# Scans and drives in pairs, loops written out, and the attention maps carried as eight rows through DRAM to GpSimd

**Trace summary.** One profiled execution on the slowest core, in us unless ns is written; L12 is line 12 of the kernel. 1 busy time (PEld: TensorE's weight loads), 2 busy tenths in 40 slices (PEclk: granted clock), 3 DMA queues, 4 the chain that ended last, 5 costly groups with the idle time before them and its releaser, 6 DMA issues. The chain is left out here.

```text
span 4159.5 us, 49327 instructions
## 1 busy us (share of the span) xinstructions
PE 3808.2 (92%) x8924; PEld 1590.0 (38%) x8924; DVE 3872.5 (93%) x5306; ACT 2908.2 (70%) x4401; POOL 3142.3 (76%) x1446
## 2 busy tenths in 40 slices
PE   5999999689999999998999999999999999999998
PEld 2444444233333333333333333333333333333333
DVE  5787887489999999999999999999999999999998
ACT  3353434277777777777777777777777777777775
POOL 0000000089999999999999999999999999999998
PEclk9999999899999999999999999999999999999999
DMA  2020201188888888888888888888878888888886
GB/s 77 0 73 21 73 0 63 57 351 326 344 343 338 346 329 354 332 340 352 312 354 335 339 339 326 341 348 343 345 309 346 342 340 344 328 343 342 343 332 251
DMA packets 199055, 1156.59 MB, mean 278 GB/s; under 512 B 30000, under 2 KB 30800, under 8 KB 67664
## 3 DMA queue, kind: packets, MB, share of 16 engines
q1 hardware_dynamic: 198736, 1153.31, 71.0%
HBM read 1118.87 MB, written 34.34 MB: 277 GB/s over the span
## 5 line engine op out<-in xcount | busy, mean ns | idle before, releaser
L1385 POOL TENSOR_TENSOR read<-state,bc_all 128x1024 f32<-128x1024 f32 x1024 | 2401.8, 2362 | 183.7 <-DVE state L1443 170.5
L1443 DVE TENSOR_TENSOR_SCAN state<-decays,p_drive 128x512 f32<-128x512 f32 x2048 | 2427.7, 1205 | 40.2 <-POOL read L1385 19.3
L1171 PE MATMUL p_y<-read,ident 128*128 128x512 f32 x4096 | 1985.8, 619 | 28.1 <-POOL read L1385 14.7
L1320 ACT ACTIVATE decays<-dt,wa 128x496 f32<-128x496 f32 x2048 | 1322.4, 698 | 19.4 <-issue 17.0
L1171 PEld LDWEIGHTS p_y<-read,ident 128*128 128x128 f32 x4096 | 790.8, 198 | 1064.0 <-issue 946.3
L1432 DVE TENSOR_TENSOR p_drive<-bc_all,p_dtx 128x512 f32<-128x512 f32 x1536 | 1036.3, 675 | 0.0
L1392 POOL TENSOR_TENSOR dtx<-dt,xconv 128x512 f32<-128x512 f32 x128 | 163.3, 1276 | 798.1 <-ACT dt L1267 798.1
L1402 POOL TENSOR_TENSOR pool_drive<-dtx,bc_all 128x1024 f32<-128x1024 f32 x256 | 603.4, 2357 | 1.6 <-DMA bc_all<-bc_scratch 1.6
L1328 ACT COPY p_drive<-pool_drive 128x1024 f32<-128x1024 f32 x256 | 259.7, 1014 | 328.0 <-POOL pool_drive L1402 328.0
L1167 PE MATMUL p_y<-xconv,d_diag 128*128 128x512 f32 x256 | 168.8, 746 | 207.0 <-DVE gated L1451 207.0
L1267 ACT COPY dt<-p_b 128x512 f32<-128x512 f32 x128 | 74.9, 585 | 300.4 <-PE p_b L1162 300.4
(11 more groups left out here) (165 smaller groups left out, 3186.5 us busy)
## 6 DMA issues: line engine op xcount, KB each, us to landing
bc_all<-bc_scratch SPq DMA_DIRECT2D x1024, 1024.0 KB, 7.4
norm_rows<-xn SPq DMA_DIRECT2D x32, 280.0 KB, 2.9
norm_in<-norm_rows SPq DMA_DIRECT2D x64, 140.0 KB, 6.1
norm_in<-norm_rows SPq DMA_DIRECT2D x64, 139.8 KB, 7.7
fresh<-in_x SPq DMA_DIRECT2D x32, 256.0 KB, 3.4
x<-in_x SPq DMA_DIRECT2D x32, 256.0 KB, 3.7
mid_x<-x SPq DMA_DIRECT2D x32, 256.0 KB, 2.7
resid<-mid_x SPq DMA_DIRECT2D x32, 256.0 KB, 7.9
```

What stands on the lines that cost most here:

```text
L1171: nc.tensor.matmul(p_y[:], ident[:], read[:, s % DEEP, :], start=False, stop=(s == N - 1)).then_inc(y_added, 1)
L1320: nc.scalar.activation(decays[s % DEEP][:].rearrange("p (q t) -> p q t", t=SIDE)[:, :, 1:], dt[b][:, :, 1:], ACT.Exp, scale=wa[m][:, s:s + ...
L1385: nc.gpsimd.tensor_tensor(read[:, s % DEEP:s % DEEP + 2, :], state[:, s % DEEP:s % DEEP + 2, :], bc_all[:, s:s + 2, 1, :], ALU.mult).then_ ...
L1443: nc.vector.tensor_tensor_scan(state[:, s % DEEP, :], decays[s % DEEP][:], p_drive[:, s % 4, :], 0.0, ALU.mult, ALU.add).then_inc(scan_don ...
```

**Starting point.**

| what | value |
|---|---|
| time, median of 3 | 4160.57 us (4159.19 to 4161.43) |
| profiled execution, its time and its span | 4161.57 us, 4159.5 us |
| busy over the span: TensorE, VectorE, ScalarE, GpSimd | 3808.2, 3872.5, 2908.2, 3142.3 us |
| 310 to 520 us (stage 1), 210 us: TensorE, VectorE, ScalarE, GpSimd | 207.72, 164.18, 90.35, 0.00 us |
| scans, 128 x 512, 2048 of them | 2427.7 us, 1205 ns each |
| GpSimd read products, 128 x 1024, 1024 of them | 2401.8 us, 2362 ns each |
| drives of VectorE, 128 x 512, 1536 of them | 1036.3 us, 675 ns each |
| map product with the image on VectorE, 88 between 100 and 800 us | 58.9 us, 686 ns each |
| DMA, 2000 to 2256 us (stage 2) | 0.86 of the engines' time, 339 GB/s |

**Reference program.**

```python
for t in range(3):                                   # stage 1, x of 32 x 32 x 64
    k = (x @ Wk); v = (x @ Wv)                       # 2 heads of 16
    attn = softmax(q . k / sqrt(16))                 # over the 1024 pixels
    logits = pooled(attn, v) @ Wmlp                  # 4 experts, top 2 kept, weights wsel
    attn_map = attn.mean(over heads)
    x_mod = x * (1.0 + attn_map * S * softplus(alpha))
    x = sum_e wsel[e] * (conv3x3(x_mod, We[e]) + be[e])
...
def step(h, inp):                                    # stage 2, 128 channels x 16 states
    dA = jnp.exp(dt_t[:, :, None] * A)
    h = dA * h + dt_t[:, :, None] * B_t[:, None, :] * u_t[:, :, None]
    y = jnp.einsum('bes,bs->be', h, C_t)
```

**Modification.** In stage 2 the scans and the drives of VectorE are made for two states at once (1024 elements an instruction), the order of the slot is written for pairs, and the projections run two units ahead instead of one, so that two stand ahead of unit 0. Loops of both stages are written out. In stage 1 one product makes eight rows (four images, two parities) of all maps, ScalarE adds 1 and copies them, SyncE stores them in DRAM and loads them broadcast to 64 partitions each, and GpSimd multiplies them with the images; the fourth convolution bank is new, and the last group norms stand elsewhere among the last convolutions.

```diff
--- before.py
+++ after.py
                     place(pick[:], 1.0, -off, [[-16, 4], [-1, EXPERTS]], n + 1)
-                    place(spread[:].rearrange("p a (h c) -> p a h c", h=2), 1.0, -off, [[-16, 4], [-8, 2], [0, 64]], n + 2)
...
         scrap = sb("scrap", [R, PIX])
-        mod_w = sb("mod_w", [R, TEAM, 128])
+        mod_w = sb("mod_w", [R, 128])
+        map_rows = sb("map_rows", [2 * TEAM, PIX])
+        map_all = sb("map_all", [128, TEAM, PIX])
...
         p_route = ctx.enter_context(nc.psum_tensor("p_route", [128, 512], f32))
-        p_conv = [ctx.enter_context(nc.psum_tensor(f"p_conv{n}", [128, 512], f32)) for n in range(3)]
-        p_modul = [ctx.enter_context(nc.psum_tensor(f"p_modul{b}", [128, 512], f32)) for b in two]
+        p_conv = [ctx.enter_context(nc.psum_tensor(f"p_conv{a}", [128, 512], f32)) for a in team]
+        p_modul = ctx.enter_context(nc.psum_tensor("p_modul", [128, 512], f32))
...
-            for k in range(PHASES - 1):
-                slot(0, k, False, True)
-            with eng.Fori(0, BODIES - 1) as i:
-                slot(i, PHASES - 1, True, True)
-                for k in range(PHASES - 1):
-                    slot(i + 1, k, True, True)
-            slot(BODIES - 1, PHASES - 1, True, False)
+            for i in range(BODIES):
+                for k in range(PHASES):
...
-            def turn(body):
-                for g in two:
-                    store(body, g)
-                    sp.wait_ge(stored[g], 32 * TEAM * body + 32 * TEAM)
-                    fetch(body + 1, g)
+            def spread_map(P):
+                sp.wait_ge(map_ready, P + 1)
+                sp.dma_start(map_scratch[:], map_rows[:]).then_inc(map_stored, 16)
+                ge(sp, padded_ready, 4 * P)
+                sp.wait_ge(map_stored, 16 * P + 16)
+                for h in two:
+                    rows = map_scratch[TEAM * h:TEAM * h + TEAM].rearrange("a n -> (a n)")
+                    sp.dma_start(map_all[CH * h:CH * h + CH, :, :].rearrange("p a n -> p (a n)"),
+                                 rows.partition_broadcast(CH)).then_inc(map_loaded, 16)
+            def slot(i, k, before, after):
+                spread_map(i * PHASES + k)
+                if k in (0, 1) and after and i < BODIES - 1:
+                    sp.wait_ge(x_norm, 2 * i + k + 1)
+                    fetch_fresh(i + 1, k)
+                if k in (2, 3) and i:
+                    store(i - 1, k - 2)
+                    sp.wait_ge(stored[k - 2], 32 * TEAM * i)
+                    fetch(i, k - 2)
             for g in two:
                 fetch_fresh(0, g)
             sp.wait_ge(zeroed, ZEROS)
             for g in two:
                 fetch(0, g)
-            for g in two:
-                sp.wait_ge(x_norm, g + 1)
-                fetch_fresh(1, g)
-            with sp.Fori(0, BODIES - 2) as i:
-                for g in two:
...
                 pe.wait_ge(ratios_ready, P + 1)
                 nc.tensor.matmul(p_small[:, P_LOGIT], c["ones"][0:R, :], ratios[:], start=True, stop=True).then_inc(logit_done, 1)
-            def modulation(P, a):
+            def modulation(P):
                 pe.wait_ge(mod_w_ready, P + 1)
-                ge(pe, padded_ready, 4 * P + a - 1)
-                nc.tensor.matmul(p_modul[a % 2][:], mod_w[:, a, :], attn[:], start=True, stop=True).then_inc(modul_done, 1)
+                ge(pe, map_ready, P)
+                nc.tensor.matmul(p_modul[:], mod_w[:], attn[:], start=True, stop=True).then_inc(modul_done, 1)
             def conv_main(i, k, a):
                 g, P = k % 2, i * PHASES + k
...
                 logits(P)
-                modulation(P, 0)
-                modulation(P, 1)
+                modulation(P)
                 if runs_conv:
                     conv_main(*last, 2)
                     conv_anti(*last, 2)
-                modulation(P, 2)
                 if runs_conv:
                     conv_main(*last, 3)
-                modulation(P, 3)
                 if runs_conv:
                     conv_anti(*last, 3)
...
             each_phase(pe, slot)
-            group_mean(4 * BODIES - 2)
-            group_var(4 * BODIES - 2)
             for a in team:
                 conv_main(BODIES - 1, PHASES - 1, a)
+                if a == 2:
+                    group_mean(4 * BODIES - 2)
                 conv_anti(BODIES - 1, PHASES - 1, a)
+                if a == 2:
+                    group_var(4 * BODIES - 2)
             group_mean(4 * BODIES - 1)
...
                     step_out(i, k - 1, 1)
+                act.wait_ge(modul_done, P + 1)
+                ge(act, map_stored, 16 * P)
+                nc.scalar.activation(map_rows[:], p_modul[0:2 * TEAM, :], ACT.Identity, bias=1.0).then_inc(map_ready, 1)
                 act.wait_ge(wsel_ready, P + 1)
                 scale_experts(P, 0)
...
+            def slot(i, k, before, after):
+                P, g = i * PHASES + k, k % 2
+                pool.wait_ge(map_loaded, 32 * P + 32)
+                for a in team:
+                    ge(pool, conv_done, 4 * (P - 2) + a + 1)
+                    nc.gpsimd.tensor_tensor(padded[g][a][:, :, 1:SIDE + 1],
+                                            map_all[:, a, :].rearrange("p (j w) -> p j w", j=ROWS2),
+                                            xc[g][a][:].rearrange("p (j w) -> p j w", j=ROWS2),
+                                            ALU.mult).then_inc(padded_ready, 1)
+            each_phase(pool, slot)
...
                 chain(nc.vector.tensor_scalar(kmap[:], r[:], float(PIX), c["gain"][0:R, 3:4], ALU.mult, ALU.mult))
-                ge(dve, modul_done, 4 * P)
-                nc.vector.tensor_scalar(mod_w[:].rearrange("p a c -> p (a c)"),
-                                        c["spread"][:].rearrange("p a c -> p (a c)"), kmap[:], None,
-                                        ALU.mult).then_inc(mod_w_ready, 1)
+                ge(dve, modul_done, P)
+                nc.vector.tensor_scalar(mod_w[:], c["spread"][:], kmap[:], None, ALU.mult).then_inc(mod_w_ready, 1)
                 late(mix_last, 3)
-                def modulate(a):
-                    dve.wait_ge(modul_done, 4 * P + a + 1)
-                    ge(dve, conv_done, 4 * (P - 2) + a + 1)
-                    nc.vector.scalar_tensor_tensor(padded[g][a][:, :, 1:SIDE + 1],
-                                                   p_modul[a % 2][:].rearrange("p (j w) -> p j w", j=ROWS2), 1.0,
-                                                   xc[g][a][:].rearrange("p (j w) -> p j w", j=ROWS2),
-                                                   ALU.add, ALU.mult).then_inc(padded_ready, 1)
...
                     stage(PHASES * BODIES - 1, 1, a)
+            step_last(*x1_last, (0, 1))
             group_norm(4 * BODIES - 2, x1[0], (x_out, 2 * BODIES - 2))
-            step_last(*x1_last, team)
+            step_last(*x1_last, (2, 3))
...
     LAG = 5
     AHEAD = 4
@@ -916,14 +905,15 @@
     CHUNKS = N // CHUNK
     PAIRS = N // 2
     BY_POOL = (0, 8)
-    BY_DVE = tuple(s for s in range(N) if s - s % 2 not in BY_POOL)
-    POOL_LEAD = 4
+    BY_DVE = tuple(p for p in range(PAIRS) if 2 * p not in BY_POOL)
+    POOL_LEAD = 6
     MOVE_LEAD = 2
-    AT = dict(gated=5, project_out=8, leave=10, hold_rows=1,
-              project_in=0, project_z=1, silus=2, project_bc=3, project_dt=3, copy_rows=4, soft=4,
-              sum_dt=7, copy_dt=8, dtx=9, copy_dtx=14)
+    AT = dict(project_out=7, leave=8, hold_rows=1,
+              project_in=9, project_z=10, silus=11, project_bc=12, project_dt=12, copy_rows=13, soft=13,
+              sum_dt=0, copy_dt=1, dtx=5, copy_dtx=15)
     ctx = ExitStack()
...
+            for i in range(BODIES):
+                units = around(i)
+                for v in range(4):
+                    slot(4 * i + 4 + v, v % 2, *units[v:v + 4])
             for v in range(4):
-                slot(UNITS - 4 + v, v % 2, last[v - 1] if v else (ROWS, 1, IMAGES - 1), last[v],
-                     last[v + 1] if v < 3 else None)
+                slot(UNITS - 4 + v, v % 2, last[v - 1] if v else (ROWS, 1, IMAGES - 1),
+                     *(last + [None, None])[v:v + 3])
         block = ctx.enter_context(nc.Block())
...
+                        project_conv(u + 2, later)
+                    if s == AT["project_z"] and later:
+                        project_z(u + 2, later)
+                    if s == AT["project_bc"] and later:
+                        project_bc(u + 2, b, later)
+                    if s == AT["project_dt"] and later:
+                        project_dt(u + 2, b, later)
                     if s == AT["sum_dt"] and after:
                         sum_dt(u + 1)
             pe.wait_ge(padded, 3)
-            project_conv(0, (ROWS, 0, 0))
-            project_z(0, (ROWS, 0, 0))
-            project_bc(0, 0, (ROWS, 0, 0))
-            project_dt(0, 0, (ROWS, 0, 0))
-            sum_dt(0)
...
+                project_conv(h, (ROWS, h, 0))
```

(162 more changed lines are left out.)

94 lines of the change are left out of this document (36 added, 58 removed).

**After the run.** The kernel now needs 2.9% less time.

The kernel took 4037.84 us (4032.97 to 4041.66) against 4160.61 us before: the ratio is 0.9705, with a 95% interval of 0.9688 to 0.9721. The forecast was 4040 us.

A forecast was written before the change was run, and what follows sets the result against it. The prediction took TensorE to bound stage 1 and VectorE stage 2, with GpSimd just below. Its terms, 58 + 3 + 58 + 7 - 6 = 120 us gained, gave 4040 us, range 3990 to 4105.

The forecast's parts named there:

- Phases of stage 1: Stage 1, 24 phases: three of four modulation products leave TensorE, 2.6 us a phase and 62 us in all, counted as 58 us.
- so the map fits in 13 us of other work: Stage 1: the map's way through ScalarE, DRAM and GpSimd takes about 11 us, weights are needed 13 us after the product.
- What a removed product was worth: Stage 1, TensorE: each modulation product removed saves about 0.87 us with the drain, 2.6 us a phase for three.
- Tail of stage 1: End of stage 1: the tail with its fourth bank gains 3 us.
- Turns of the loop: Stage 2: the six turns of the loop that vanish gain 7 us.
- Units of stage 2: Stage 2, VectorE: scans and drives in pairs gain 0.45 us a unit, 58 us over 128 units.
- The 0.05 us of fixed cost for each of 14 instructions: Stage 2, VectorE: 8 scans and 6 drives fewer a unit save 0.7 us at least; a scan directly after its drive returns 0.2.
- GpSimd as the next limit: Stage 2: GpSimd, at 24.5 us a unit, stands just below VectorE and will take some of the rest of the gain.
- the fear that the hand-over of whole pairs to it eats the gain: Slower case: hand-over to GpSimd eats stage 2's gain and the map's way takes 19 us: 4240 us; chance of slower 0.04.
- Head of stage 2: Start of stage 2: the second projection that now stands ahead of unit 0 costs 6 us.

**Why the prediction was right in its sum, and where its terms were off.**

The forecast was 4040 us, as a sum of 58 us from the phases of stage 1, 3 from its tail, 58 from the units of stage 2, 7 from its loop turns, less 6 for the second projection at the head. The kernel took 4037.84 us. The sum was right by luck: two of its terms were much too small and two were too large, and they made up for each other. In the profiled executions the five terms measure 46.0, 14.0, about 43, about 30 and -5.1 us.

The main cause of the measured outcome is in two parts. TensorE, which sets the pace of stage 1, has three products fewer in each of its 24 phases: 29.91 to 27.91 us a phase, 46.0 us in all. And VectorE, which sets the pace of the 128 units of stage 2, works in instructions of 1024 elements and no longer stops at the turns of a loop: 73.4 us from the first scan to the end. In stage 2 the pairs carry the gain: with each of them split again and nothing else changed the kernel took 4141.20 us, 103.4 more.

- **Phases of stage 1, forecast 58 us, measured 46.0.** That TensorE's work sets the phase was right: with three products of 512 columns put back on TensorE it was busy all the time between 310 and 520 us and the kernel took 4058.71 us. The step that failed is "so the map fits in 13 us of other work". The map's way took 13.6 us in the phase shown, not 11: the load to its first use 7.0 instead of 5.1, and the first GpSimd product 2.1 instead of 1.3. TensorE did not wait for the map, but ScalarE did (3.25 us in the phase shown), and the image step that stood behind it on ScalarE came too late for TensorE's score. With that one step moved ahead the kernel took 4013.44 us, 24.4 less.
- **What a removed product was worth, forecast 0.87 us.** It was worth more than its columns. The forecast took 0.87 from the recorded length of two products; in the same trace the distance from start to start was 0.95 us for these two and 1.05 for each of the others, and the convolution beside each took 0.1 us longer. The map products ran over 64 partitions among products over 128. Products put back with 128 partitions gave phases of 28.72 us, with 64 partitions 29.36. This surplus hid part of the new wait: the two errors of the first term have opposite signs.
- **Tail of stage 1, forecast 3 us, measured 14.0.** This was read from the two traces and not run apart. The forecast saw the fourth bank and not the order: before, TensorE waited 9.42 us for a group norm that stood ahead of the last convolutions.
- **Turns of the loop, forecast 7 us, measured 27.4.** With only the loops of stage 2 written out, the kernel before took 4132.93 us instead of 4160.29 (30.1 us less from the first scan to the end in the profiled execution). The forecast counted about one microsecond for each of six turns and showed no row of one. Five turns cost 3.8 to 6.4 us each, and the place where the loop is left 1.7; in the turn shown TensorE, VectorE and ScalarE all stand still.
- **Units of stage 2, forecast 0.45 us each and 58 in all; measured about 43 in all** (73.4 us less the 30.1 that the written-out loops alone bring by their trace from first scan to end). The 0.05 us of fixed cost for each of 14 instructions held: with each pair split again, units went from 25.20 to 25.92 us. The step that was mis-sized is what the new order gives back. A scan that waits for the drive made just ahead of it loses 0.18 us, and it does so at two places of a unit and not at one. So an undisturbed unit went from 25.56 to 25.20 us, by 0.36.
- **Single long units of stage 2, for which the forecast had no term.** Eight units took 26.6 us, about 11 us in all. In each of them the clock granted to TensorE fell to 1.2 GHz for some microseconds, and later VectorE waited 1.3 us for ScalarE's copy of GpSimd's drives. With one drive placed ahead of a scan the kernel took 4016.79 us, 21.0 less; about 7 us of this lie in undisturbed units, and about 11 are the units of 26.6 us, of which none was left.
- **GpSimd as the next limit, and the fear that the hand-over of whole pairs to it eats the gain.** What VectorE waited for in stage 2 was ScalarE's copy of GpSimd's drives (11.8 us after, 10.4 with the drive moved), not GpSimd's own work. The fear came true in part: with written-out loops and single instructions in both, the new order took 65 us more than the old one from first scan to end, and the pairs brought 109.
- **Head of stage 2, forecast 6 us lost, measured 5.1.** Right in size; read from the two traces, with nothing run apart.

**What to carry to other kernels.**

Price a removed instruction by the distance between starts with and without it, neighbours included, and then ask whom it kept busy: the next wait behind it takes its share (here 1.76 of 2.57 us). When work moves to a longer way, look not only at the engine that needs the result but at every queue in which something waits for it, and put what does not need it ahead. A loop turn is cheap only if the trace shows it: read one before counting it. When a change shifts the order of all engines, sort the units by length before dividing a gain by their number: a few long ones can hold half of it.

**What the runs showed of the hardware that was not expected.**

- A matmul of 512 float32 columns over 64 partitions among others over 128 took 1.05 us from start to start instead of 0.86 and delayed its two neighbours by about 0.1 us each.
- The turn of a loop cost the pipeline of engines 3.8 to 6.4 us, with TensorE standing still 4.60 us and ScalarE 3.34 us in the turn shown.
- A scan placed directly behind the drive that it reads started 0.18 us later than with another instruction between, 1.30 instead of 1.12 us after the drive's start.
- In the kernel after, the granted clock of TensorE fell to 1.2 GHz near the start of eight units of stage 2, and these eight took 26.6 us instead of 25.2. With three products put back in stage 1 there were nine units of 26.6 us, with these over 64 partitions 13, and every one of them had such a fall. In the kernel before such falls stood in 58 units and cost 44 of them at most 0.15 us.
